# Another order in the first tiles, and queries weighted one tile later, in a fused state-space and mixture-of-experts kernel

### What is the reference?

```python
xn = _layernorm(x)                                   # 2048 tokens x 128
# state space, 4 heads, chunks of 64 in the reference
z, x, Bg, Cg, dd_dt, dd_A, trap, angles = split(xn @ W_in)
theta = cumsum(angles[:, :, None, :] * dt[..., None], axis=1)
K = _rope(_rmsnorm(Bg, B_norm_w)[:, :, None, :] + B_bias, theta)
Q = _rope(_rmsnorm(Cg, C_norm_w)[:, :, None, :] + C_bias, theta)
S = einsum('bcihn,bcjhn->bcijh', Q, K) * g * decay   # scores within a chunk
y = S @ x  +  (Q * exp(ell)) @ Hprev  + D * x        # within, across, skip
attn = (y * silu(z)) @ W_out
# experts
w, idx = top_k(softmax(xn @ Wr + br), 2); w = w / w.sum()
for ei in range(16):
    h = silu(xn @ W1[ei]) * (xn @ W3[ei])            # 128 -> 512
    y = _layernorm(h @ W2[ei]) * gamma[ei] + beta[ei]
    out += combine[:, ei] * y
return x + attn + out
```

### What was edited?

- TensorE turns and raises blocks 0 and 1 and finishes block 0 (`down`) ahead of the first keys and queries; two matmuls of 128 x 512 that nothing reads stand ahead of block 0.
- The transposes of keys and queries are two functions; in the first tile the state product stands between them.
- On GpSimd the queries of tile t-1 are weighted by the decay (`weigh_q`) in iteration t, behind the first `finish`, and no longer at the end of iteration t-1; gathers run 5 blocks ahead in place of 6; stores stand behind the next block's `finish`. The first two iterations have lists of their own.
- The experts of the blocks are picked by two ScalarE instructions with an accumulated sign and four small GpSimd ones, in place of nine VectorE ones; their transpose stands in the middle of the decay sums, and the block table is cast in the first one-hot step and no longer in the second.
- The products of angles and step sizes are made for two tiles per instruction. Bank cuts come in the order 0, 1, 2, 3, the first three ahead of the first keys. ScalarE's and VectorE's orders in the first iterations follow.

The core of the diff (declarations of semaphores and small renamings are left out):

```diff
+    LEAD = 5
+    WARM_BLOCKS = 2
-    CUT = (0, 1, 3, 2)
+    CUT = (0, 1, 2, 3)
-        bn_kq = sd[:, 0:2, :]
+        bn_kq = sd[:, 2:4, :]
...
@@ -458,11 +461,12 @@
             load_row(2)
             sp_.wait_ge(blk_e_ready, 1)
             for t in range(NT):
+                if t > 3 and takes(t - 1):
+                    load_row(t - 1)
                 for b in blocks_of(t):
-                    if t > 2 and takes(t) and b == blocks_of(t)[0]:
-                        load_row(t)
                     for u in sets(b):
                         load(u)
+            load_row(NT - 1)
...
-            for t in range(NT):
-                last = g.tensor_tensor(turns[:, t, :].rearrange("p (h n) -> p h n", n=NA),
-                                       bc(nar[:, t, 3 * NH:3 * NH + NA], NH, 0), bc(dtp[:, t, :], NA, 1), ALU.mult)
-                if t % TB == TB - 1:
+            pool.wait_ge(counted, 1)
+            g.tensor_scalar(behind[0:NU], full_n[0:NU], NE - 0.5, -2.0 * NE, ALU.is_gt, ALU.mult)
+            link(g.tensor_tensor(full_n[0:NU], full_n[0:NU], mix_n[0:NU], ALU.add))
+            link(g.tensor_tensor(full_n[0:NU], full_n[0:NU], behind[0:NU], ALU.add))
+            g.tensor_scalar(full_n[0:NU], full_n[0:NU], 2.0 * NE, 2.0 * (NE - 1), ALU.add, ALU.min)\
+                .then_inc(expert_ready, 1)
+
+
+            for t in range(0, NT, 2):
+                last = g.tensor_tensor(turns[:, t:t + 2, :].rearrange("p t (h n) -> p t h n", n=NA),
+                                       bc(nar[:, t:t + 2, 3 * NH:3 * NH + NA], NH, 1), bc(dtp[:, t:t + 2, :], NA, 2),
+                                       ALU.mult)
+                if t % TB == TB - 2:
...
-            square_own(0)
-            for t in range(SUMMED, NT):
+            for t in range(SUMMED, NT - 1):
                 cut_rows(t)
             pool.wait_ge(xn_out, 16 * NBATCH)
             pool.wait_ge(gidx_ready, 1)
+            gather(0)
+            cut_rows(NT - 1)
...
-            gather(0)
-            gather(1)
-            rms_pow(0)
-            gather(2)
-            gather(3)
-            rot_sine(0)
-            for b in range(4, SLOTS):
-                gather(b)
-            pool.wait_ge(sidx_ready, 1)
...
+            def begin():
+
+                gather(1)
+                rms_pow(0)
+                gather(2)
+                gather(3)
+                square_own(0)
+                rot_sine(0)
+                gather(4)
+                finish(0)
+                square_own(1)
+                pool.wait_ge(sidx_ready, 1)
+
+            def second_tile():
+
+                rms_pow(1)
+                gather(5)
+                rot_sine(1)
+                gather(6)
+                finish(1)
+                store(0)
+                gather(7)
+                square_own(2)
+                finish(2)
+                gather(8)
+                store(1)
+                gather(9)
+
             def iteration(t, first, second, blocks):
                 b0, b1, b2 = blocks
-                if first and t > 0:
+                if t < 2:
+                    (begin, second_tile)[t]()
+                    return
+                if first:
                     rms_pow(t)
                 if b0 is not None:
                     finish(b0 - 2)
-                    gather(b0 + SLOTS)
-                if first and t > 0:
+                    gather(b0 + LEAD)
+
+                weigh_q(t - 1)
+                if first:
                     rot_sine(t)
+                if b1 is not None:
+                    finish(b1 - 2)
+                if t == 2:
+                    store(b0 - 3)
                 if b0 is not None:
                     store(b0 - 2)
                 if t + 1 < NT:
                     square_own(t + 1)
                 if b1 is not None:
-                    finish(b1 - 2)
-                    gather(b1 + SLOTS)
+                    gather(b1 + LEAD)
+                if b2 is not None:
+                    finish(b2 - 2)
+                if b1 is not None:
                     store(b1 - 2)
                 if b2 is not None:
-                    finish(b2 - 2)
-                    gather(b2 + SLOTS)
+                    gather(b2 + LEAD)
                     store(b2 - 2)
-                if first:
-                    weigh_q(t)
             weave(iteration)
...
@@ -789,29 +831,34 @@
                     .then_inc(s["bc_psum"], 1)
 
             for t in range(SUMMED):
+                if t == SUMMED // 2:
+                    pe.wait_ge(expert_ready, 1)
+                    pe.wait_ge(omb_ready, 1)
+                    nc.tensor.transpose(bank[3][0:1, 0:NU], full_n[0:NU], ident[0:NU, 0:NU]).then_inc(expert_psum, 1)
                 sum_decays(t)
             sum_turns(0)
             pe.wait_ge(pos_used, 1)
             project_x(0)
             project_bc(0)
             invert(0)
-            pe.wait_ge(expert_ready, 1)
-            pe.wait_ge(omb_ready, 1)
-            nc.tensor.transpose(bank[3][0:1, 0:NU], full_n[0:NU], ident[0:NU, 0:NU]).then_inc(expert_psum, 1)
             sum_turns(1)
+            invert(1)
             sum_turns(2)
-            invert(1)
             sum_turns(3)
 
...
-                    pe.wait_ge(theta_ready, CUT.index(3) + 1)
                 again(pe, s["sd_ready"], t)
                 for h in range(NH):
                     last = nc.tensor.transpose(bank[2][:, h * P:(h + 1) * P], kq[:, 0, h, :], ident[:, :])
                 last.then_inc(s["kT_psum"], 1)
+
+            def turn_q(t):
+
+                if t == 0:
+                    pe.wait_ge(theta_ready, NBATCH)
                 if t > 0 and t % 2 == 0:
                     pe.wait_ge(f["gl_ready"], blocks_of(t)[1] + 1)
                 else:
...
+            def begin():
+
+                pe.wait_ge(sidx_ready, 1)
+                for _ in range(WARM_BLOCKS):
+                    m(bank[6][:, :], ident[:, :], xnT[:, 0:512], start=True, stop=True)
+                turn_block(0)
+                pe.wait_ge(theta_ready, 2)
+                rise(0)
+                turn_block(1)
+                rise(1)
+                turn_block(2)
+                down(0)
+                turn_block(3)
+                turn_k(0)
+                state_product(0)
+                turn_q(0)
+
             def iteration(t, first, second, blocks):
                 b0, b1, b2 = blocks
-                begins, ends_ = t == 0, t == NT
-                if begins:
-                    pe.wait_ge(sidx_ready, 1)
-                    turn_block(b0)
-                    pe.wait_ge(theta_ready, 2)
-                    rise(b0)
-                    turn_block(b0 + 1)
-                    turn_kq(t)
-                    turn_block(b0 + 2)
-                elif first:
+                ends_ = t == NT
+                if t == 0:
+                    begin()
+                    return
+                if first:
                     project_x(t)
                 if ends_:
                     down(b0 - 1)
-                if first and not begins:
+                if first:
                     project_bc(t)
                 if t >= 2:
                     project_out(t - 2)
-                if b0 is not None and not begins:
+                if b0 is not None:
                     rise(b0)
                     turn_h(b0 - 1)
                 if second:
                     scores(t - 1)
-                if b0 is not None and not ends_ and not begins:
+                if b0 is not None and not ends_:
                     down(b0 - 1)
                     turn_block(b0 + 2)
                 if b1 is not None:
@@ -979,8 +1038,9 @@
                 if b1 is not None:
                     down(b1 - 1)
                     turn_block(b1 + 2)
-                if first and not begins:
-                    turn_kq(t)
+                if first:
+                    turn_k(t)
+                    turn_q(t)
                 if b2 is not None:
                     rise(b2)
                     down(b2 - 1)
...
@@ -1039,6 +1099,11 @@
             a(lrow[0:NT * NH, :], bank[2][0:NT * NH, 3 * NT * NH:3 * NT * NH + P], ACT.Copy).then_inc(lrow_ready, 1)
             act.wait_ge(g_ready, 1)
             a(lnG, gmax, ACT.Ln).then_inc(lng_ready, 1)
+
+            act.wait_ge(ends_ready, 1)
+            a(cmp_f[0:NU], ends[0:NU], ACT.Sign, scale=-1.0, bias=at_full[0:NU, 0:1], accum_out=full_n[0:NU, 0:1])
+            a(cmp_m[0:NU], ends_l[0:NU], ACT.Sign, scale=-1.0, bias=from_mix[0:NU, 0:1], accum_out=mix_n[0:NU, 0:1])\
+                .then_inc(counted, 1)
...
                              bias=lnw[:, t, h:h + 1])
                 last.then_inc(decay_ready, 1)
 
-            def sines(t):
+            def absolutes(t):
                 act.wait_ge(theta_ready, (1, 2, NBATCH, NBATCH)[t // TB])
                 act.wait_ge(s["sq_done"], 2 * (t + 1) if t == 0 else 2 * t)
                 a(ang[:, :], theta[:, t, :], ACT.Abs).then_inc(s["ang_ready"], 1)
+
+            def sines(t):
+
```

(157 more changed lines are left out.)

4 lines of the change are left out of this document (removed).

### What did one profiled run look like?

The page is one execution under the profiler, slowest core; times in us unless marked ns, Lnnn a source line. Parts: engine busy times, 40 slices in busy tenths (PEclk is TensorE's granted clock), DMA queues, the critical chain, the costliest instruction groups (busy, mean ns, idle before and its releaser), DMA issues.

```text
span 276.4 us, 7214 instructions
## 1 busy us (share of the span) xinstructions
PE 244.8 (89%) x2091; PEld 216.1 (78%) x2094; DVE 222.6 (81%) x596; ACT 146.2 (53%) x492; POOL 205.9 (75%) x279
## 2 busy tenths in 40 slices
PE   2999997399999999999999999999999999998500
PEld 0857964398998998899989979997898899897300
DVE  4768998967979989896989879699789787976445
ACT  1765989546463463737354654636372746352033
POOL 8648997846898979788897978898688776656300
PEclk9999999779999999999999999999999999999855
DMA  5450826965878978888888987888988888681195
GB/s 157 165 159 8 296 92 195 289 201 168 236 223 245 294 224 243 268 249 246 260 271 248 309 266 221 252 266 217 274 228 282 245 244 246 196 248 47 34 286 155
DMA packets 68278, 60.48 MB, mean 219 GB/s; under 512 B 6544, under 2 KB 52240, under 8 KB 68240
## 3 DMA queue, kind: packets, MB, share of 16 engines
q1 hardware_dynamic: 65680, 54.78, 66.3%
q0 software_dynamic: 2560, 5.25, 7.1%
HBM read 55.22 MB, written 4.78 MB: 217 GB/s over the span
## 4 chain that ended last, share of the span: by engine, by line
PE 44%; POOL 15%; issue 10%; DVE 6%; DMA 3%; SPq 1%; ACT 1%; POOLq 1%; DVEq 0%; ACTq 0%
PE bank L897 12%; PE bank L942 6%; POOL res_dram L654 4%; PE bank L892 4%; POOL blk L597 4%; PE bank L838 4%; PE bank L830 3%; POOL qs L639 2%; DMA decay<-res_dram 2%; PE bank L865 2%; PE bank L813 2%; POOL rstd L647 2%; PE bank L783 2%; PE bank L874 2%; PE bank L820 2%
## 5 line engine op out<-in xcount | busy, mean ns | idle before, releaser
L897 PE MATMUL bank<-blkT,w_up 128*128 128x128 f32 x512 | 64.9, 281 | 1.3 <-ACT blkT L1113 1.2
L897 PEld LDWEIGHTS bank<-blkT,w_up 128*128 128x128 f32 x512 | 61.6, 196 | 2.2 <-ACT blkT L1113 1.0
L654 POOL DMA_INDIRECT res_dram<-xrow,sidx x40 | 42.1, 1052 | 20.7 <-DVE xrow L1451 14.2
L597 POOL DMA_INDIRECT blk<-xn_dram,gidx x40 | 42.8, 1069 | 9.3 <-issue 7.0
L942 PE MATMUL bank<-w,xrow 128*128 128x128 f32 x256 | 34.6, 278 | 1.2 <-DVE xrow L1438 1.2
L1119 ACT ACTIVATE xrow<-bank 128x512 f32<-128x512 f32 x40 | 24.4, 610 | 16.8 <-PE bank L897 8.5
L942 PEld LDWEIGHTS bank<-w,xrow 128*128 128x128 f32 x256 | 31.1, 192 | 2.5 <-issue 2.5
L1423 DVE TENSOR_TENSOR xrow<-xrow,bank 128x512 f32<-128x512 f32 x40 | 27.3, 682 | 5.2 <-issue 2.7
L1349 DVE SCALAR_TENSOR_TENSOR kq<-sd,rms,bias_kq 128x512 f32<-128x512 f32 x32 | 22.7, 751 | 6.3 <-issue 5.2
L1113 ACT ACTIVATE blkT<-bank 128x128 f32<-128x128 f32 x40 | 11.5, 287 | 27.5 <-PE bank L883 22.8
L1080 ACT ACTIVATE kqT<-bank 128x512 f32<-128x512 f32 x16 | 9.6, 598 | 29.4 <-issue 21.8
(11 more groups left out here) (244 smaller groups left out, 623.3 us busy)
## 6 DMA issues: line engine op xcount, KB each, us to landing
w_up<-in_L_ffn_W_dram SPq DMA_DIRECT2D x96, 256.0 KB
w<-in_L_ffn_W_dram SPq DMA_DIRECT2D x48, 256.0 KB
e_row<-e_dram SPq DMA_DIRECT2D x12, 256.0 KB
decay<-l_dram SPq DMA_DIRECT2D x4, 512.0 KB, 5.3
gam<-in_L_ffn_gamma_dram SPq DMA_DIRECT2D x32, 64.0 KB
shift_y<-in_L_ffn_beta_dram SPq DMA_DIRECT2D x32, 64.0 KB
acc<-in_L_attn_u_dram SPq DMA_DIRECT2D x4, 256.0 KB, 3.5
xn_dram<-xrow SPq DMA_DIRECT2D x4, 256.0 KB, 6.0
```

What stands on the lines that cost most here:

```text
L597: g.indirect_dma_start(out=blk[:, b % SLOTS, :], out_offset=None, in_=xn_dram, in_offset=bass.IndirectOffsetOnAxis(ap=gidx[:, entry(b):ent ...
L654: g.indirect_dma_start(out=res_dram, in_=res[:, b % HALF, :], in_offset=None, out_offset=bass.IndirectOffsetOnAxis(ap=sidx[:, entry(b):ent ...
L897: last = m(bank[out][:, c * P:(c + 1) * P], w_up[:, u % SETS, n, c * P:(c + 1) * P], blkT[:, b % 2, :], start=True, stop=True)
```

### What were the times without the change?

| | before |
|---|---|
| time, median of 3 runs | 276.88 us (275.64 to 278.03) |
| the profiled execution: time / span | 278.11 us / 276.4 us |
| TensorE matmul (PE) busy | 244.8 us, 89% |
| VectorE (DVE) busy | 222.6 us, 81% |
| GpSimd (POOL) busy | 205.9 us, 75% |
| ScalarE (ACT) busy | 146.2 us, 53% |
| granted TensorE clock, mean | 0.958 |
| PE busy, 0 to 50 us | 40.8 us |
| PE busy, 60 to 250 us | 188.35 us |
| PE busy, 262 to 276 us | 0.00 us |

### What was predicted before the run?

TensorE was taken to bound the woven loop, so the gain had to come ahead of the first mixed block: 3.06 + 1.80 = 4.86 us, less 0.6, about 4.3, giving 272.6 us, between 269.5 and 276.5 with 8 chances in 10.

### What happened to the run time?

The kernel now needs 10.4% more time.

The changed kernel takes 306.6 us (median of 10 runs, 304.03 to 309.83) beside 277.33 us for the kernel before on the same chips (median of 10, 275.59 to 279.59). The ratio is 1.104, with a 95% interval of 1.099 to 1.109: slower by a tenth. The ratio leaves out the changed kernel's slow executions, of 309 us and more. The profiled execution took 305.64 us, with a span of 303.9 us beside 276.4 us.

The account below looks back on a forecast made before the run.

Parts of the forecast that it names:

- the loop can only fail to be fed: Woven loop: TensorE is the limit, busy 39.76 of 40 us, so reordering other engines cannot shorten it, only fail to feed it.
- the late weighting: Rival, loop: queries weighted next turn reach TensorE late, 0.6 us in twelve tiles, 7.2 us, 279.8 us; slower by over 1%: 0.09.
- The opening's gain: Ahead of the first mixed block: 3.06 + 1.80 = 4.86 us, less 0.6 us for ScalarE's added work, about 4.3 us.
- The clock's part: First block's matmuls: two earlier matmuls and the second block pulled forward remove most of 1.80 us (3.75 against 1.95 us).
- The picking's part: Opening, on the way to the lists of rows: taking the picking of experts off VectorE saves 3.06 us.
- the opening's gain reaches the end: Whole kernel: about 4.3 us gained ahead of the first mixed block counts in full; the last stage is hardly touched.

### Why was the prediction wrong?

The kernel was to fall to 272.6 us and went to 306.6 us, outside the range of 269.5 to 276.5 us.

**The main cause.** The move of the queries' weighting into the next tile's turn, between GpSimd's gather and its sines, makes a VectorE instruction stall. With only that move made in the kernel before, the kernel took 302.1 us beside 276.29, 25.8 us more, of which 21.6 us are in the loop; the changed kernel with only that move taken back took 281.8 us. What the move does is to make GpSimd's run of SBUF-reading instructions (weighting and two sine products) start when VectorE starts the shift of a finished block, which reads two tensors from SBUF. In nine tiles the shift takes 3.13 us instead of 0.34, up to 0.16 us past the end of the run. VectorE's product stands behind it in the queue and TensorE waits for the product, 23.4 us in all. With a memset of the same tile in the weighting's place, which writes but reads nothing, the shift is 0.34 us and the kernel took 276.66 us. With the product ahead of the shift, and GpSimd as it was, the product took its plain 0.68 us and the kernel 298.7 us. A memset was shorter than the weighting (0.55 against 1.28 us), but together with the second run no account by GpSimd's queue alone is left.

The Trainium skill, page "SBUF — State Buffer", section "Who interferes with whom", states that a VectorE instruction with two SBUF inputs contends with a GpSimd instruction that reads SBUF, and not with one that only writes it, since the second input comes through a read port that the two share. The traces agree: 3.13 us beside the weighting, 0.34 us beside the memset, 0.68 us for the product with one input in PSUM (the memory that TensorE writes).

**That the loop can only fail to be fed** was right, and was the step at which more should have been asked. The prediction read from the windows that TensorE is busy 39.76 of 40 us, and GpSimd 33.33. A busy share tells whether an engine has time for a moved operation. It doesn't tell what the other engines do at that moment. The rows that would have told it were in the trace before. In a turn of the loop the shift and the first sine product meet end to start:

```profile
116.44 0.34 DVE L1451 SCALAR_TENSOR_TENSOR xrow<-xrow,rstd,shift_y 128x128 f32<-128x128 f32 x1
...
116.78 0.74 POOL L617 TENSOR_TENSOR rot<-kq,trig 128x256 f32<-128x256 f32 x1
```

A 1.28 us operation put ahead of that sine is likely to meet this shift. And the price of such a meeting stood in the opening, where the two cosine products of the first tile, which read two tensors from SBUF, are alike and only the second overlaps the sines:

```profile
51.28 0.43 DVE L1366 TENSOR_TENSOR rot<-kq,trig 128x256 f32<-128x256 f32 x1
51.63 2.18 DVE L1367 TENSOR_TENSOR rot<-kq,trig 128x256 f32<-128x256 f32 x1
...
52.11 0.74 POOL L617 TENSOR_TENSOR rot<-kq,trig 128x256 f32<-128x256 f32 x1
...
52.78 0.73 POOL L618 TENSOR_TENSOR rot<-kq,trig 128x256 f32<-128x256 f32 x1
```

2.18 us instead of 0.43, and it ends 0.30 us behind the second sine.

**The failed step** is the price of the late weighting. The prediction took lateness to TensorE as its only cost, an estimated 0.6 us in each of twelve tiles, 7.2 us, and left it out of the sum. In the changed kernel that wait does not occur at all; with the weighting moved behind the sines it does, 5.5 us in eight tiles, and the kernel took 280.5 us. The cost that set the time was another one, 2.79 us in each of nine tiles on VectorE, 25.1 us, and it was not among the terms.

**The opening's gain** came out right in size, but not by the steps given for it. The prediction gave 3.06 us for the picking of experts off VectorE, 1.80 us for the clock, and took 0.6 us off, 4.3 us; the first mixed block starts 4.20 us earlier in the changed kernel and 4.40 us earlier in the one with both the weighting and the stores back in their old places. The clock's part held: the first block's matmuls took 2.02 us instead of 3.75, at a granted clock of 1.00 instead of 0.66 between 50 and 60 us. The picking's part did not: the first gather is issued at 45.19 us instead of 46.35, 1.16 us earlier and not 3.06. TensorE turns the first block 2.59 us earlier (49.57 instead of 52.16) because the rows also came sooner after the issue, 4.38 us instead of 5.81, and no term of the sum spoke of that; that the total fits is in part luck. Why they came sooner was not tried. From issue to turn it is 3.99 to 4.39 us in the six kernels traced with the new opening, and 5.81 and 9.10 us in the two with the old one. Nor is the gain steady: with the weighting in its own turn, a stalled cosine product of the first tile (1.92 us) left only 2.0 us of it.

**That the opening's gain reaches the end** was too much. With the weighting and the stores back and everything else of the change in, the kernel took 275.39 us beside 276.76 us, ratio 0.9945 (0.9911 to 0.9979): 1.4 us of the 4.4. About 2.3 us go back in the loop, whose first four pairs of tiles take 25.8 to 26.5 us instead of 25.2. Why was not tried.

**That the stores behind the next block's power of the variance (`finish`) are free** was assumed without a word. With the weighting in its own turn the loop took 184.4 us with them and 179.8 us without, 4.6 us (281.8 and 275.4 us in all): the last store and the weighting then stand ahead of the power of the next tile's mean square, and VectorE's norm of keys and queries waits for it.

**What stays open.** The loop, from the first mixed block to the last, took 208.3 us instead of 177.5, 30.8 us more; with the move alone it was 21.6 us more, so some 9 us come only together with the rest of the change, and they were not taken apart. Of the 30.8 us, 22.5 us are idle time of TensorE and 8.3 us are slower matmuls: the same work kept it busy 184.1 us instead of 175.9, at a mean granted clock of 0.97 instead of 1.00. Behind the wait of 2.67 us that ends at 140.21 us the granted clock is 0.72 (140.0 to 141.8 us) and then 0.50 (141.8 to 144.0 us), where it was 1.00 from 135 to 140 us. Over the first two pairs of tiles, with three stalled shifts, it stayed 1.00 (59.12 to 118.71 us). No run holds the clock and removes the stalls, so how far the one follows from the other is argued and not shown. With the memset, and so without a stalled shift, the loop was still 3.0 us longer than before (180.5 and 177.5 us).

### What carries over to other kernels?

Before an operation is moved into GpSimd's queue, read in the timeline which VectorE instruction runs at that moment, and whether it reads two tensors from SBUF; if it does, the move can cost the length of the whole unbroken run on GpSimd (here 2.73 us for an instruction of 0.34), and the idle share of neither engine shows it. A mean that grew (349 to 1006 ns) with an unchanged median (347 and 350 ns) is the sign: look for the instances, and for what the other engine ends just ahead of them. And when one order is undone and the time doesn't fall back to where it was, a second order leans on it: here the late stores cost 4.6 us in the loop once the weighting stood behind them.

### What was not expected of the hardware?

The shift lost to three GpSimd instructions in a row, 1.28, 0.73 and 0.72 us, although it was in VectorE's queue through both changes from one to the next: 3.13 us, nine times with a spread of 0.02 us. The same page of the Trainium skill, "SBUF — State Buffer", section "SBUF: two separate sides", says that whoever starts first gets the shared pair for the whole instruction and the other fully blocks. The nine shifts agree that the loser blocks altogether, but the wait here lasted over a run of instructions and not one.

It does not always last that long. In the opening of the changed kernel the second cosine product gets in between the two sines, and each side loses some time:

```profile
52.26 0.43 DVE L1441 TENSOR_TENSOR rot<-kq,trig 128x256 f32<-128x256 f32 x1 [0.20 <-ACT trig L1145]
52.30 0.97 POOL L633 TENSOR_TENSOR rot<-kq,trig 128x256 f32<-128x256 f32 x1
...
52.60 0.95 DVE L1442 TENSOR_TENSOR rot<-kq,trig 128x256 f32<-128x256 f32 x1
53.24 0.90 POOL L634 TENSOR_TENSOR rot<-kq,trig 128x256 f32<-128x256 f32 x1
```

The sines take 0.97 and 0.90 us instead of 0.73, the second cosine 0.95 instead of 0.43. In the kernel with the weighting in its own turn the same four instructions went the other way, the first cosine taking 1.92 us past both sines, although cosine and sine started only 0.29 and 0.11 us earlier there. So that a stall lasts over GpSimd's whole run holds for the nine shifts and is no rule; what decides it is open.

The record of the long shift begins 0.35 us ahead of the weighting's record, and the shift needs only 0.34 us, yet it lost; ahead of the sines, with the same 0.35 us, it won. The weighting's inputs had been ready long before, those of the sines only since the norm just ahead of the shift. That the weighting was accepted earlier than its record shows is an explanation of mine, and it was not tried.
